# A layer with 32 routed experts on one core: two scatter sums, gate/up products in half columns, four experts loaded ahead, denser slot tables, large loads moved

## The chip, the cores and the metric

The kernel runs on one core of a Trainium2 chip. The metric is the device time of one execution in microseconds (us), the median of several runs. The engines are TensorE (PE; its weight loads are listed as PEld), VectorE (DVE), ScalarE (ACT), GpSimd (POOL) and SyncE (SP), which here only issues transfers.

## What is computed

A post-norm layer over 2048 tokens of 512 features, float32: `x1 = layernorm(x + attention(x))`, then `layernorm(x1 + moe(x1))`. Attention has 32 heads of 16 features in 8 groups with shared keys and values, over 2 sequences of 1024. The part behind it, cut down:

```
logits = x @ gate_w.T                      # 32 experts in 8 groups
keep the 3 groups with the highest maximum, others to 0; softmax; the best 6 experts, weights * 16
pos = running count of tokens per expert;  valid = pos < 96
xb[e, pos] = x[token]                      # 96 slots per expert
g, u = split(xb[e] @ w_gate_up[e])         # 512 -> 2 * 352
yb[e] = (silu(g) * u) @ w_down[e]          # 352 -> 512
out[token] = sum over its 6 slots of weight * yb   +   shared expert (512 -> 2 * 704 -> 512)
```

## The kernel before

Every engine has its program written out by hand, with semaphores between them; SP's and POOL's transfers are issued in program order. The stages:

**Projections and attention.** `attend_*` runs 16 units (a sequence and a group of 4 heads), each with 16 steps: the first 8 for the unit's first half of queries, the next 8 for the second. TensorE computes transposed scores of a unit (L812), weighs values (L795), and at the same time streams plain scores of what comes next (L753), of which VectorE takes row maxima (L870). GpSimd splits the maxima in three bfloat16 parts (`split_max`, L422 to L431), and SP writes them as rows of the operand `Qa` (`max_to_rows`, L378). TensorE waits for these rows ahead of step 0 and step 8 of a unit. In SP's `attend_sync` the order per unit is: the previous unit's second output (`store_o`, L661), the operands of the unit after next (`load_unit`, L637 and L640), the maxima for this unit's second half, this unit's first output, the maxima for the next unit's first half. Ahead of all units stand nine large loads for later stages (L666 to L676): `Wo`, its bias, the shared expert's weights.

**Mix and routing.** Output projection, layernorm, `x1` stored twice by ScalarE's queue (`x1_rows` for gathers and `total` as the sum to which experts add), logits (L998, four column tiles of 32 in float32), then `route_vector`: a chain of small VectorE operations that picks experts and counts positions.

**Shared expert and slot tables.** `shared_*` runs 4 blocks of 512 tokens with 6 steps each: five steps of a gate and an up product (L1264, a half step of 4 float32 products of 512 columns each, that is 8 records), and a last one with both remainders in one product (L1254). VectorE multiplies (`shared_hidden`, L1358; L1351 and L1353 for the remainders). Between them the slot tables are built: for 4 experts (`GE`) one-hot matrices on VectorE (`onehots`, L1324, one buffer for 4 experts), products with token facts on TensorE (`slot_parts`, L1299), a copy, and a small product (`slot_table`, L1315). The table of 4 experts is made every two steps, the last at step 22 of 23; at step 23 VectorE turns the table into slot sources, destinations and weights (`slot_rows`, L1378 to L1397).

**Experts.** 32 experts, four sets of buffers (`GR`). SP loads the weights of an expert (`load_wgu`, L1405, 1408 KB; `load_wd`, L1409 and L1410, 512 and 192 KB): experts 0 and 1 ahead of the loop, all others behind the last shared product and the tables. GpSimd gathers the 96 rows of an expert (L1458) and adds its output to `total` with an accumulating indirect transfer (L1476), each of which waits for the one before. TensorE's order for expert e is: gate/up of e+1 (L1514), transposes of the rows of e+2 (L1503), down product of e (L1524). ScalarE and VectorE work between them (L1548, L1555, L1573, L1584).

**Finish.** TensorE computes the shared expert's down product (L1608, L1612, the latter in two row tiles); VectorE adds it to `total`, read back, and normalises each tile of 128 tokens (L1632 to L1643).

Of the kernel before, what the change touches and what calls it, by code (L numbers as in the profile page):

```python
# [28 lines left out]
P = 128  # L29
# [24 lines left out]
FT = [(0, 128), (128, 128), (256, 96)]  # L54
# [4 lines left out]
SLOT_EXPERTS = 2  # L59
GE = 4  # L60
FIRST_TABLE_STEP = 6
# [8 lines left out]
def build(nc, x, Wq, bq, Wk, bk, Wv, bv, Wo, bo, gate_w, w_gate_up, w_down, ws_gate_up, ws_down, out):  # L70
# [8 lines left out]
    total = nc.dram_tensor("total", (T + C, H), F32).ap()  # L79

    with ExitStack() as ctx:
# [40 lines left out]
        zero_part = sb("zero_part", [C, H // 8], F32, low)  # L122
# [81 lines left out]
        wgu += [sb(f"wgu{k}", [P, HC, 2 * I], F32, st6) for k in range(2, GR)]  # L204
        wd += [sb(f"wd{k}", [P, len(FT), H], F32, st6) for k in range(2, GR)]
# [3 lines left out]
        e_out = [sb(f"e_out{k}", [C, H], F32, st6) for k in range(2)]  # L209
        st6.close()  # L210


        st5 = ExitStack()
        f_in = [sb(f"f_in{n}", [P, FP, H], F32, st5) for n in range(TT // FP)]
# [97 lines left out]
        spare_stored = sem("spare_stored")  # L312

# [3 lines left out]
        cols_ready = sem("cols_ready")  # L317
        gathered = [sem(f"gathered{k}") for k in range(GR)]
# [7 lines left out]
        scattered = sem("scattered")  # L326

        f_loaded = [sem(f"f_loaded{n}") for n in range(TT // FP)]
        f_pre = sem("f_pre")
        f_stats = sem("f_stats")  # L330
# [323 lines left out]
        def attend_sync(sp):  # L654
# [11 lines left out]
            sp.dma_start(Wo_sb[:], Wo.rearrange("(c p) n -> p c n", p=P)).then_inc(w2_loaded, 16)  # L666
            sp.dma_start(bo_bc[:], bo.rearrange("(a n) -> a n", a=1).broadcast_to([P, H])).then_inc(w2_loaded, 16)
            full = SI // P
            for col, off, n in ((0, 0, full * P), (full * P, SI, full * P), (2 * full * P, full * P, TAIL),
                                (2 * full * P + TAIL, SI + full * P, TAIL)):  # L670
                sp.dma_start(wsgu[:, :, col:col + n],
                             ws_gate_up[:, off:off + n].rearrange("(c p) n -> p c n", p=P)).then_inc(w2_loaded, 16)
            sp.dma_start(wsd[:, 0:full, :],
                         ws_down[0:full * P, :].rearrange("(c p) n -> p c n", p=P)).then_inc(w2_loaded, 16)
            for row in (0, TAIL):
                sp.dma_start(wsd[row:row + TAIL, full, :], ws_down[full * P:SI, :]).then_inc(w2_loaded, 16)  # L676


            def emit(u, buf, _):
# [386 lines left out]
        def mix_scalar(act):  # L1066
# [7 lines left out]
            for b in range(NB):  # L1074
                for k in range(2):
# [30 lines left out]
                    for rows in (x1_rows, total):  # L1106
                        act.dma_start(rows[blk * BLK:(blk + 1) * BLK, :].rearrange("(t p) h -> p t h", p=P),
                                      x1_out[k][:]).then_inc(x1_stored[k], 16)
# [5 lines left out]
        def route_masks(pool):  # L1114
# [18 lines left out]
            pool.dma_start(total[T:T + C, :].rearrange("p (a n) -> p a n", a=8),  # L1133
                           zero_part[:].rearrange("p (a n) -> p a n", a=1).broadcast_to([C, 8, H // 8])).then_inc(spare_stored, 16)
# [8 lines left out]
        def route_vector(dve):  # L1143
# [65 lines left out]
            link(nc.vector.tensor_tensor(tile_cum[:], tile_cum[:], tile_count[:], ALU.subtract))  # L1209
            dve.wait_ge(pos_done, 1)  # L1210
# [38 lines left out]
        def gate_up(pe, blk, f):  # L1249
# [7 lines left out]
            else:  # L1257
                if step == 1:
                    pe.wait_ge(s_silu, 1)
                for dst, off, done in ((gate_bank(blk, f), 0, s_gate), (up_bank(blk, f), (NSF - 1) * P, s_up)):  # L1260
                    if step == 1 and off > 0:
                        pe.wait_ge(s_hidden, 3)
                    for c in range(HC):
                        last = nc.tensor.matmul(dst, wsgu[:, c, off + f0:off + f0 + P], x1T[blk][:, c, :],  # L1264
                                                start=(c == 0), stop=(c == HC - 1))
                    last.then_inc(done, 1)

        def shared_tensor(pe):
            pe.wait_ge(x1T_kept, TT + 2)
            pe.wait_ge(pre_done, TT + 2 * BT)  # L1270
            for blk in range(NBLK):
                for f in range(AHEAD if blk == 0 else 0, NSF):
                    step = NSF * blk + f
                    gate_up(pe, blk, f)
                    if step == AHEAD + 1:
                        route_tensor(pe)
                    if step in TABLE_STEPS:
                        slot_parts(pe, TABLE_STEPS.index(step))
                    if step - 1 in TABLE_STEPS:
                        slot_table(pe, TABLE_STEPS.index(step - 1))  # L1280

        def table_experts(step):

            n = SLOT_EXPERTS * (step - FIRST_TABLE_STEP)
            return range(n, n + SLOT_EXPERTS) if 0 <= n < E else ()

        TABLES_MADE = FIRST_TABLE_STEP + E // SLOT_EXPERTS

        TABLE_STEPS = [FIRST_TABLE_STEP + 2 * g + 1 for g in range(E // GE)]

# [49 lines left out]
        def shared_scalar(act):  # L1340
            for blk in range(NBLK):
                for f in range(NSF):
                    if blk > 0 or f > AHEAD:
                        shared_silu(act, blk, f)
                    if NSF * blk + f in TABLE_STEPS:
                        keep_parts(act, TABLE_STEPS.index(NSF * blk + f))

# [12 lines left out]
        def shared_vector(dve):  # L1360
            for blk in range(NBLK):
                for f in range(NSF):
                    step = NSF * blk + f
                    if step == TABLES_MADE + 1:
                        slot_rows(dve)
                    made = table_experts(step + 1)
                    hidden_first = f == NSF - 1 or (len(made) > 0 and made[0] % GE == 0)
                    for e in () if hidden_first else made:
                        onehots(dve, e)
                    if step > AHEAD + 1:  # L1370
                        shared_hidden(dve, blk, f)
                    for e in made if hidden_first else ():
                        onehots(dve, e)
# [24 lines left out]

        SLOT_STEPS = 7
# [23 lines left out]
        def experts_sync(sp):  # L1423
            def emit(e, k, r):
                if known(e, 0, 1):
                    return
                if not known(e, 2, 3):
                    sp.wait_ge(e_up, e - GR + 1)
                load_wgu(sp, e, k)
                if not known(e, 2, 3):  # L1430
                    sp.wait_ge(e_down, e - GR + 1)
                load_wd(sp, e, k)

            sp.wait_ge(s_gate, NSF * NBLK)
            sp.wait_ge(table_done, E // GE)
            sp.wait_ge(hot_ready, E)
            by_rounds(sp, emit)

        def experts_pool(pool):
# [19 lines left out]
            def columns(e, k):  # L1461

                if not known(e, *range(GR)):
                    pool.wait_ge(e_scaled, e - GR + 1)
                    pool.wait_ge(scattered, 16 * (e - GR + 1))
# [4 lines left out]
            def add(e, k):  # L1470
                pool.wait_ge(e_scaled, e + 1)
                pool.wait_ge(cols_ready, 2 * e + 2)
                if not known(e, 0):
                    pool.wait_ge(scattered, 16 * e)
                settle(pool)
                pool.indirect_dma_start(total, bass.IndirectOffsetOnAxis(ap=dst_i[k][:, 0:1], axis=0), e_out[k % 2][:], None,  # L1476
# [250 lines left out]
```

## Time and profile before

| | us |
|---|---|
| median of 3 runs (1415.62 to 1416.55) | 1416.04 |
| the profiled execution | 1417.6 |
| its span, first to last instruction | 1415.9 |
| TensorE busy in the span | 1359.2 (96%) |
| VectorE, ScalarE, GpSimd busy | 861.3, 654.2, 212.2 |
| moved by transfers | 157.72 MB, mean 111 GB/s |

A busy time says that an instruction was running, not that the engine was at its best: matmuls are pipelined. The granted clock of TensorE is given as a share of full speed; it has two levels, 1.2 and 2.4 GHz, so 0.61 over a stretch is mostly the lower one. The DMA share is the mean busy share of the 16 DMA engines, and can pass 1 where transfers overlap.

### The profile page before, as it was taken

What the parts mean: (1) busy time and instruction counts of PE and PEld (TensorE: products, weight loads), DVE (VectorE), ACT (ScalarE), POOL (GpSimd) and SP (SyncE); (2) the same over time, 40 slices, a digit from 0 to 9 for tenths busy, and PEclk for the clock granted to TensorE, in tenths of its full rate; (3) what the DMA queues carried; (4) which work ended last, traced back from release to release, by engine and by line L of the source; (5) the groups of instructions that cost most, each with busy time, mean ns of one, the idle gap of its engine ahead of it and who ended that gap; (6) DMA issues with size and microseconds to landing.
All of it is one profiled execution on the core that took longest, in us unless ns stands there. A gap on an engine that the chain in (4) does not pass through costs nothing.

```text
span 1415.9 us, 32739 instructions
## 1 busy us (share of the span) xinstructions
PE 1359.2 (96%) x13401; PEld 682.9 (48%) x13401; DVE 861.3 (61%) x997; ACT 654.2 (46%) x1297; POOL 212.2 (15%) x381
## 2 busy tenths in 40 slices
PE   8998799999999999999999988999997999999997
PEld 4544344444444444444434334444446787878543
DVE  3587688888888888888888343586541111111154
ACT  2225577777777777777777741211110111101000
POOL 1112310000000000000002405000002333333100
PEclk9999899999999999999999999999998999999999
DMA  5437111111011110111112326311007999999321
GB/s 183 136 95 213 30 44 46 38 45 34 22 45 46 38 45 14 41 45 38 49 50 75 100 77 236 119 62 62 1 0 225 315 324 328 326 333 314 91 113 59
DMA packets 90585, 157.72 MB, mean 111 GB/s; under 512 B 11536, under 2 KB 33168, under 8 KB 90464
## 3 DMA queue, kind: packets, MB, share of 16 engines
q1 hardware_dynamic: 78240, 130.58, 29.3%
q0 software_dynamic: 5696, 12.78, 4.1%
q10 hardware_dynamic: 6528, 12.58, 2.4%
q8 instruction: 96, 1.57, 0.5%
q14 instruction: 25, 0.20, 0.0%
HBM read 119.93 MB, written 35.59 MB: 110 GB/s over the span
## 4 chain that ended last, share of the span: by engine, by line
PE 86%; DVE 4%; ACT 3%; DMA 3%; issue 2%; SPq 2%; POOL 0%; DVEq 0%; POOLq 0%
PE pair L795 16%; PE pair L812 14%; PE pair L753 13%; PE pair L1514 11%; PE pair L1264 8%; PE pair L1524 6%; PE pair L1608 5%; PE pair L509 4%; PE pair L974 4%; ACT probs L894 2%; ACT o_sb L884 1%; PE pair L490 1%; PE pair L1503 1%; DMA Qa<-max_split 1%; PE pair L1612 1%
## 5 line engine op out<-in xcount | busy, mean ns | idle before, releaser
L870 DVE TENSOR_REDUCE rowmax<-pair 128x1 f32<-128x1024 f32 x512 | 603.1, 1218 | 86.6 <-PE pair L753 74.9
L894 ACT ACTIVATE probs<-pair 128x512 f32<-128x512 f32 x1024 | 535.5, 602 | 164.8 <-PE pair L812 163.5
L812 PE MATMUL pair<-Qa,Ka 99*32 99x512 bf16 x4096 | 406.0, 380 | 14.0 <-DMA Qa<-max_split 13.4
L753 PE MATMUL pair<-Ka,Qa 96*32 96x512 bf16 x3904 | 391.3, 381 | 0.2 <-DVE rowmax L870 0.2
L795 PE MATMUL pair<-probs,V_unit 128*32 128x512 f32 x2048 | 267.1, 595 | 5.6 <-ACT probs L894 2.5
L812 PEld LDWEIGHTS pair<-Qa,Ka 99*32 99x32 bf16 x4096 | 115.8, 97 | 173.4 <-ACT probs L894 77.3
L753 PEld LDWEIGHTS pair<-Ka,Qa 96*32 96x32 bf16 x3904 | 110.1, 96 | 177.4 <-DVE rowmax L870 82.4
L1514 PEld LDWEIGHTS pair<-xgT,wgu 128*128 128x128 f32 (+1 forms) x1536 | 165.9, 186 | 16.9 <-issue 15.3
L1514 PE MATMUL pair<-xgT,wgu 128*128 128x96 f32 (+1 forms) x1536 | 165.6, 269 | 1.2 <-ACT xgT L1548 1.2
L1264 PE MATMUL pair<-x1T,wsgu 128*128 128x512 f32 x320 | 144.6, 607 | 2.0 <-DVE s_hid L1358 2.0
L1555 ACT ACTIVATE e_sig<-pair 128x192 f32<-128x192 f32 x32 | 10.6, 331 | 222.8 <-PE pair L1514 222.8
L1573 DVE TENSOR_TENSOR e_hid<-e_sig,pair 128x192 f32<-128x192 f32 x32 | 11.3, 354 | 160.0 <-ACT e_sig L1557 160.0
L1264 PEld LDWEIGHTS pair<-x1T,wsgu 128*128 128x128 f32 x320 | 60.9, 195 | 75.9 <-issue 72.9
L422 POOL CAST max_split<-max_full 16x128 bf16<-16x128 f32 x32 | 9.0, 282 | 589.4 <-DVE max_full L875 589.4
L795 PEld LDWEIGHTS pair<-probs,V_unit 128*32 128x32 f32 x2048 | 60.7, 109 | 63.6 <-ACT probs L894 35.8
L1524 PE MATMUL pair<-wd,e_hid 128*96 128x512 f32 (+1 forms) x192 | 87.6, 592 | 0.0
L1476 POOL DMA_INDIRECT total<-e_out,dst_i x32 | 46.6, 1455 | 152.1 <-DMA total<-e_out,dst_i 110.9
L1608 PE MATMUL pair<-wsd,s_hid 128*128 128x512 f32 x144 | 64.1, 596 | 0.0
L974 PE MATMUL pair<-Wo_sb,num 128*128 128x512 f32 x128 | 60.9, 615 | 2.0 <-DVE pre L1046 2.0
L1584 DVE TENSOR_SCALAR e_out<-pair,w_col 96x512 f32<-96x512 f32 x32 | 23.9, 747 | 61.4 <-PE pair L1524 61.4
L509 PE MATMUL pair<-xT,Wq_sb 128*128 128x512 f32 x128 | 59.0, 593 | 0.0
L1324 DVE TENSOR_TENSOR onehot<-iota_c,slot_of 128x1536 bf16<-128x1536 bf16 x32 | 54.1, 1754 | 0.2
(163 smaller groups left out, 838.7 us busy)
## 6 DMA issues: line engine op xcount, KB each, us to landing
wgu<-in_L_ffn_w_gate_up SPq DMA_DIRECT2D x32, 1408.0 KB, 10.1
wd<-in_L_ffn_w_down SPq DMA_DIRECT2D x32, 512.0 KB, 5.0
o_raw<-o_sb SPq DMA_DIRECT2D x32, 256.0 KB, 2.1
q_parts<-qk_split SPq DMA_DIRECT2D x48, 128.0 KB
Qa<-q_parts SPq DMA_DIRECT2D x32, 192.0 KB
wd<-in_L_ffn_w_down SPq DMA_DIRECT2D x32, 192.0 KB, 6.5
Qa<-q_parts SPq DMA_DIRECT2D x32, 128.0 KB
num<-o_raw SPq DMA_DIRECT2D x16, 256.0 KB
```

What stands on the lines that cost most here:

```text
L509: last = nc.tensor.matmul(job_bank(blk, j), w[:, c, :], xT[k][:, c, :], start=(c == 0), stop=(c == HC - 1))
L753: mm = nc.tensor.matmul(pair[n % 2][c:c + 32, half * 512:(half + 1) * 512], Qa[buf][0:KR, qb, h, qt * P + c:qt * P + c + 32], Ka[buf][0:KR ...
L795: last = nc.tensor.matmul(bank(7)[32 * h:32 * h + 32, :], V_unit[buf][:, kt, :], probs[s % 2][:, h, :], start=(kt == 0), stop=(kt == QT - ...
L812: mm = nc.tensor.matmul(bank(4 + (buf + n) % 3)[c:c + 32, :], Ka[buf][0:KM, kt * P + c:kt * P + c + 32], Qa[buf][0:KM, qb, h, :], start=Tr ...
L870: nc.vector.tensor_reduce(rowmax[qb][:, n:n + 1], tile[:], AX.X, ALU.max).then_inc(s_reduced, 1)
L894: nc.scalar.activation(probs[s % 2][:, h, :], bank(4 + (buf + n) % 3), ACT.Exp).then_inc(exp_done, 1)
L974: mm = nc.tensor.matmul(bank(t % 2), num[k][:, c, t * P:(t + 1) * P], Wo_sb[:, c, :], start=(c == 0), stop=(c == HC - 1))
L1264: last = nc.tensor.matmul(dst, wsgu[:, c, off + f0:off + f0 + P], x1T[blk][:, c, :], start=(c == 0), stop=(c == HC - 1))
L1324: nc.vector.tensor_tensor(onehot[:, :, e % GE, :], iota_c[:], col.broadcast_to([P, TT, C]), ALU.is_equal)\
L1514: last = nc.tensor.matmul(bank(b0)[0:fn, f * C:(f + 1) * C], wgu[k][:, c, off + f0:off + f0 + fn], xgT[k % 2][:, c, :], start=(c == 0), st ...
L1524: last = nc.tensor.matmul(bank(5 + k % 2)[0:C, :], e_hid[k % 2][0:fn, f, :], wd[k][0:fn, f, :], start=(f == 0), stop=(f == len(FT) - 1))
L1608: nc.tensor.matmul(bank(DOWN_BANKS[t % 8]), hid(blk, f)[:, tok], wsd[:, f, :], start=(f == 0), stop=False)
```

## The change

- **Two sums.** `total` becomes two arrays. Even experts add to the first, which starts as `x1`, odd ones to the second, which is cleared by a new transfer of 4 MB of zeros (`clear_total`). Each has its own semaphore, so a scatter waits for the one two experts earlier. `e_out` has 4 buffers instead of 2. In the finish both are read, and VectorE adds them (one more operation per tile).
- **Half columns.** A gate or up product of 128 columns becomes two of 64, in the two halves of the array (`tile_position` 0 and 64), alternating. 352 columns become 6 pieces, the last of which repeats 32 columns; the down weights get 32 rows of zeros in that place (cleared once by VectorE), and their third piece comes in two transfers.
- **Four ahead.** Experts 2 and 3 are loaded too before the loop, as soon as the tables are made; their buffers lie elsewhere.
- **Denser tables.** A step is counted as two half steps (11 per block: five times gate and up, and the last). `slot_parts` stands at half steps 13, 16, ... 34, also between a gate and an up product; `slot_rows` at 36. One product of the first block (`shared_hidden(dve, 0, 4)`) is done earlier in the routing chain.
- **Loads moved.** The nine large loads go from ahead of unit 0 to behind the transfers of unit 0, and `clear_total` follows them.

```
-FT = [(0, 128), (128, 128), (256, 96)]
+FT = [(0, 128), (128, 128), (256, 128)]
+PIECES = [(0, 0), (1, 64), (2, 128), (3, 192), (4, 256), (5, 288)]
-FIRST_TABLE_STEP = 6
+FIRST_PARTS = 13
+PARTS_EVERY = 3
...
+            def clear_total():
+                sp.wait_ge(spare_zero, 1)
+                sp.dma_start(total[1][0:T, :].rearrange("(p r) (a n) -> p (r a) n", p=P, a=2),
+                             zero_part[:].rearrange("p (a n) -> p a n", a=1).broadcast_to([P, 2 * T // P, H // 2]))\
+                    .then_inc(zero_stored, 16)
+
+            def load_later_weights():
...
+                if first:
+                    load_later_weights()
+                    clear_total()
...
+            shared_hidden(dve, 0, AHEAD + 2)
             dve.wait_ge(pos_done, 1)
...
+            sp.wait_ge(table_done, E // GE)
+            sp.wait_ge(hot_ready, E)
+            sp.wait_ge(spare_stored, 32)
+            sp.wait_ge(zero_stored, 16)
+            for k in range(2, GR):
+                load_wgu(sp, k, k)
+                load_wd(sp, k, k)
...
-                    gate_up(pe, blk, f)
+                    gate_up(pe, blk, f, lambda: tables_tensor(pe, HALVES * blk + 2 * f))
...
+                    tables_tensor(pe, HALVES * blk + min(2 * f + 1, HALVES - 1))
...
+        HALVES = 2 * NSF - 1
+        PARTS_AT = [FIRST_PARTS + PARTS_EVERY * g for g in range(E // GE)]
+        ROWS_AT = PARTS_AT[-1] + 2
...
-            sp.dma_start(wd[k][0:FT[2][1], 2, :], src[2 * P:I, :]).then_inc(wd_loaded[k], 16)
+            sp.dma_start(wd[k][0:64, 2, :], src[2 * P:2 * P + 64, :]).then_inc(wd_loaded[k], 16)
+            sp.dma_start(wd[k][96:P, 2, :], src[2 * P + 64:I, :]).then_inc(wd_loaded[k], 16)
...
-                pool.indirect_dma_start(total, bass.IndirectOffsetOnAxis(ap=dst_i[k][:, 0:1], axis=0), e_out[k % 2][:], None,
-                                        compute_op=ALU.add).then_inc(scattered, 16)
+                pool.indirect_dma_start(total[k % 2], bass.IndirectOffsetOnAxis(ap=dst_i[k][:, 0:1], axis=0), e_out[k][:], None,
+                                        compute_op=ALU.add).then_inc(scattered[k % 2], 16)
...
-                    for f, (f0, fn) in enumerate(FT):
+                    for f in range(len(FT)):
                         for c in range(HC):
-                            last = nc.tensor.matmul(bank(b0)[0:fn, f * C:(f + 1) * C], wgu[k][:, c, off + f0:off + f0 + fn],
-                                                    xgT[k % 2][:, c, :], start=(c == 0), stop=(c == HC - 1))
+                            for i, f0 in PIECES[2 * f:2 * f + 2]:
+                                row = i % 2 * 64
+                                last = nc.tensor.matmul(bank(b0)[row:row + 64, f * C:(f + 1) * C],
+                                                        wgu[k][:, c, off + f0:off + f0 + 64], xgT[k % 2][:, c, :],
+                                                        start=(c == 0), stop=(c == HC - 1), tile_position=(0, row))
...
+                nc.vector.tensor_tensor(row, f_two[t // FP][:, t % FP, :], row, ALU.add).then_inc(f_sum, 1)
```

## Rows read from the trace of the kernel before

**Rows 1.** Stretches (us): engines busy (x instructions), granted PEclk, DMA share, GB/s

```profile
149.00:154.00 5.00, 5.00 (x48) 1.93 (x52) 1.32 (x2) 2.15 (x4) 0.00 (x0) 0.57 0.01 3
...
915.00:919.00 4.00, 4.00 (x7) 1.56 (x6) 3.69 (x25) 0.49 (x1) 0.00 (x0) 0.64 1.03 380
923.00:927.00 4.00, 4.00 (x11) 1.73 (x10) 3.83 (x6) 0.00 (x0) 0.00 (x0) 1.00 1.04 409
...
1074.00:1084.00 10.00, 9.03 (x54) 8.56 (x52) 0.19 (x1) 1.18 (x4) 1.57 (x5) 0.61 1.01 314
...
1100.00:1300.00 200.00, 200.00 (x1496) 160.64 (x1495) 32.28 (x76) 21.22 (x75) 71.90 (x126) 1.00 1.04 326
```

**Rows 2.** The chain that ended last, in the expert loop: start us, us, what

```profile
1131.38 4.91 PE pair L1514 x48
1136.29 0.33 PE pair L1503 x4
1136.62 2.58 PE pair L1524 x6
...
1329.07 8.58 PE pair L1608 x20
```

**Rows 3.** Weight loads of one expert by shape: xcount | busy us, mean ns

```profile
L1514 PEld LDWEIGHTS pair<-xgT,wgu 128*128 128x128 f32 x31 | 3.6, 192 | 0.2 <-issue 0.2
L1514 PEld LDWEIGHTS pair<-xgT,wgu 128*96 128x96 f32 x16 | 1.5, 165 | 0.0
```

**Rows 4.** Time to landing: the gate/up weights (L1405), and a scatter's median

```profile
DMA to landing us min/median/max: 6.0/10.1/14.8
...
total<-e_out,dst_i POOLq DMA_INDIRECT x32, 6.9
```

**Rows 5.** Attention units 0 to 2: SP's issues, GpSimd's last split, TensorE's wait, L676's landing

```profile
119.29 0.41 SPq L666 DMA_DIRECT2D Wo_sb<-in_L_attn_Wo  x1
...
130.53 2.93 SPq L676 DMA_DIRECT2D wsd<-in_L_ffn_ws_down  x2
...
138.64 1.86 SPq L378 DMA_DIRECT2D Qa<-max_split  x3
...
167.33 2.90 SPq L378 DMA_DIRECT2D Qa<-max_split  x3
...
210.61 2.75 SPq L378 DMA_DIRECT2D Qa<-max_split  x3
...
131.17 0.42 POOL L431 TENSOR_TENSOR max_split<-max_rest,max_split 16x128 bf16<-16x128 f32 x1 [0.18 <-POOL max_split L428]
...
148.97 0.62 PE L812 MATMUL pair<-Qa,Ka 99*32 99x512 bf16 x4 [12.02 <-DMA Qa<-max_split]
...
DMA to landing us min/median/max: 9.1/9.4/9.7
```

**Rows 6.** Start of the shared products, their end, and the first expert, in order of time

```profile
943.07 14.00 PE L1264 MATMUL pair<-x1T,wsgu 128*128 128x512 f32 x32 [2.01 <-DVE s_hid L1358]
...
1062.60 3.68 PE L1254 MATMUL pair<-x1T,wsgu 128*128 128x512 f32 x8
...
1067.65 0.42 DVE L1353 TENSOR_TENSOR s_hid<-s_sig,pair 64x256 f32<-64x256 f32 x1
...
1073.41 0.88 PE L1503 MATMUL pair<-ident,xg 96*128 96x96 f32 x4 [7.13 <-DMA xg<-x_rows,src_i]
...
1074.86 8.41 PE L1514 MATMUL pair<-xgT,wgu 128*128 128x96 f32 x48 [0.58 <-ACT xgT L1548]
```

**Rows 7.** The chain around the logit products in column tiles

```profile
902.26 1.01 PE pair L998 x32
903.27 3.65 PE pair L974 x8
```

**Rows 8.** VectorE: one-hots by shape (xcount | busy, mean ns); the last pair's first addition

```profile
L1324 DVE TENSOR_TENSOR onehot<-iota_c,slot_of 128x1536 bf16<-128x1536 bf16 x32 | 54.1, 1754 | 0.2
...
1407.69 0.69 DVE L1632 TENSOR_TENSOR f_in<-pair,f_in 128x512 f32<-128x512 f32 x1 [4.21 <-PE pair L1612]
```

More of the change, by code:

```diff
@@ L317, in build @@
         cols_ready = sem("cols_ready")
+        gap_clear = sem("gap_clear")
         gathered = [sem(f"gathered{k}") for k in range(GR)]
@@ L325, in build @@
         e_scaled = sem("e_scaled")
-        scattered = sem("scattered")
+        scattered = [sem(f"scattered{a}") for a in range(2)]
         f_loaded = [sem(f"f_loaded{n}") for n in range(TT // FP)]
         f_pre = sem("f_pre")
+        f_sum = sem("f_sum")
         f_stats = sem("f_stats")
@@ L1259, in gate_up, with gate_up_half @@
                     pe.wait_ge(s_silu, 1)
[L1260 to L1266, printed above, removed]
+                gate_up_half(pe, blk, f, gate_bank(blk, f), 0, s_gate)
+                between()
+                if step == 1:
+                    pe.wait_ge(s_hidden, 3)
+                gate_up_half(pe, blk, f, up_bank(blk, f), (NSF - 1) * P, s_up)
+        def gate_up_half(pe, blk, f, dst, off, done):
+            for c in range(HC):
+                last = nc.tensor.matmul(dst, wsgu[:, c, off + f * P:off + f * P + P], x1T[blk][:, c, :],
+                                        start=(c == 0), stop=(c == HC - 1))
+            last.then_inc(done, 1)
         def shared_tensor(pe):
@@ L1342, in shared_scalar @@
                 for f in range(NSF):
[L1343 to L1346, printed above, removed]
+                    for half in range(HALVES * blk + 2 * f, HALVES * blk + min(2 * f + 2, HALVES)):
+                        if half == HALVES * blk + 2 * f and (blk > 0 or f > AHEAD):
+                            shared_silu(act, blk, f)
+                        if half in PARTS_AT:
+                            keep_parts(act, PARTS_AT.index(half))
         def shared_hidden(dve, blk, f):
@@ L1360, in shared_vector @@
         def shared_vector(dve):
+            made = 0
             for blk in range(NBLK):
-                for f in range(NSF):
-                    step = NSF * blk + f
-                    if step == TABLES_MADE + 1:
+                for half in range(HALVES):
+                    now = HALVES * blk + half
+                    f = half // 2
+                    if now == ROWS_AT:
                         slot_rows(dve)
[L1366 to L1370, printed above, removed]
+                    group = (now - FIRST_PARTS + PARTS_EVERY - 1) // PARTS_EVERY
+                    if 0 <= group < E // GE:
+                        left = GE * (group + 1) - made
+                        here = left if now in PARTS_AT else min(left, 2 if half % 2 > 0 else 1)
+                        for e in range(made, made + here):
+                            onehots(dve, e)
+                        made += here
+                    if NSF * blk + f > AHEAD + 2 and (half % 2 > 0 or f == NSF - 1):
                         shared_hidden(dve, blk, f)
-                    for e in made if hidden_first else ():
-                        onehots(dve, e)
         def slot_rows(dve):
@@ L1625, in finish_vector @@
         def finish_vector(dve):
-            dve.wait_ge(scattered, 16 * E)
+            for a in range(2):
+                dve.wait_ge(scattered[a], 16 * (E // 2))
             for t in range(TT):
@@ L1646, in finish_scalar @@
         def finish_scalar(act):
-            act.wait_ge(scattered, 16 * E)
+            for a in range(2):
+                act.wait_ge(scattered[a], 16 * (E // 2))
             for t in range(TT):
```

121 lines of the change are left out of this document (66 added, 55 removed).

## The prediction

> **What bounds the kernel now.** I read the stages first, then the chain of work that ended last, then the queues. Each stage is bound by something else.
>
> In the expert loop TensorE never rests: 200.00 of 200 us busy at full clock [rows 1]. The chain there is one pattern per expert: 4.91 us of gate/up products (48 records: 24 float32 products, two passes each), 0.33 of transposes, 2.58 of down products, 7.82 in all [rows 2]. The reader should see that the 4.91 is set by weight loads. A pass moves only 96 columns, and four passes of that length, the transposes, take 0.33, so 0.0825 each; 48 would be 3.96. But the loads keep the load path busy throughout: 3.6 us for 31 loads of 128 columns, 1.5 for 16 of 96 [rows 3]. These sums carry the tail of a last load; the spacing that fits 4.91 is 0.112 for 128 columns and 0.085 for 96 (32 x 0.112 + 16 x 0.085 = 4.94).
>
> The DMA engines are just as full there: share 1.04 at 326 GB/s, where weights alone went at 409 [rows 1]. By the sizes issued an expert needs 1408 + 512 + 192 KB of weights, 192 KB gathered and 192 scattered, 2.556 MB; in 7.82 us that is 327 GB/s. TensorE sets the pace, and the transfers only just keep up. The scatters form a third chain, in which each waits for the one before to land, 6.9 us after its issue [rows 4].
>
> Outside the loop TensorE has four holes: 12.02 us in attention unit 0, 2.01 at the start of the shared products, 7.13 before the first expert [rows 5, 6], and the first expert's products at a granted clock of 0.61, 8.41 us instead of 4.91 [rows 1, 6].
>
> **Half columns.** A pair of 64-column products goes to two halves of the array. This shape is not in the trace. The nearest are the logit products, four 32-column tiles in float32: 32 records of 128 moving columns in 1.01 us [rows 7]. A pass of 128 columns takes 0.0825 x 128/96 = 0.11 us by itself, so 32 in turn would need 3.5: tiles do load and multiply side by side. Eight groups of four at 0.11 make 0.88; the other 0.13 is the entry into the tiles. So a pair of 64-column passes should cost what one moving pass of 96 columns costs, 0.0825, the load of 64 columns (about half of 0.112) being hidden behind it: 48 pairs, 3.96. If two loads go in turn, 0.112 - 2 x 0.027 = 0.058 each (0.027 per 32 columns, from 0.112 to 0.085), 96 cost 5.57. I take 3.96, as the logit rows are nearest.
>
> Entry and exit are new. Entry: 0.13 by the logits. Exit: the eight full-width records after them take 3.65; in a steady stream 20 such records take 8.58 [rows 2], so 8 take 3.43: 0.22. Each comes once per expert, 0.35; the small transposes behind the exit should wait a little less than those full products, so I take 0.32. The Trainium skill has a rule against this edit in TensorEngine Tiling (Array Packing), Key Properties: changing the tiling mode drains the engine. The trace agrees, with the 0.13 and 0.22 us; without a drain the loop would gain 32 x 0.32 = 10.2 more.
>
> Expert: 3.96 + 0.32 + 0.33 + 2.58 = 7.19. Loop before, from the first gate/up at 1074.86 to the first product behind the experts at 1329.07 (last row of [rows 2]): 254.2. After: 32 x 4.28 + 31 x 0.33 + 32 x 2.58 + 0.7 for the copy ahead of expert 1 = 230.5, with the first expert at full clock (its idle time ahead falls to some 2 us, and the 2.01 us hole was followed by 32 records in 14.00 us, full speed [rows 6]). **-23.7**. The down products have 128 instead of 96 rows in their third piece: no time, since columns are moved, not rows.
>
> **Two sums, four outputs.** With 6.9 us to land and the next issue behind that, a single chain would bind at 7.19; two chains have 14.4. So this edit is worth nothing alone and is the cover for the first. The scatter work in the engines is the same.
>
> **Transfers in the loop.** At 7.19 the demand is 356 GB/s. A load is issued about three periods ahead (21.6 us) and lands after 10.1 [rows 4], 11.5 of slack; two more experts lie ready at the start, so little backlog opens the loop. If the engines cannot exceed 326 GB/s, an expert costs them 7.84, they fall behind by 0.65 in each of 27, 17.6, and 11.5 to 14 of it is covered: 4 to 6 lost. At 356 nothing. If contention of two scatters lowers them to 310, 8.25 per expert: 28 minus 13, 15 lost. I take **+3.5**. The third piece of the down weights in two transfers adds an issue of some 0.35 us per expert to SP, which waits for TensorE anyway.
>
> **Tables and start.** The tables of 4 experts now come every 3 half steps from half step 13, so the last is made at 35 of 43; eight half steps of 3.5 us (32 records, four halves, 14.00 [rows 6]) remain, 28 us. In them fall the slot rows, all four gathers and the loads of experts 2 and 3. VectorE has 4 x 1.754 of one-hots [rows 8] plus one or two products of 0.7 in 10.6 us or more: it fits, with little to spare. Before, the last shared product ends at 1066.3 and the first gate/up starts at 1074.86, 8.6 later [rows 6]. After, the last hidden product still has to end (1068.07, 1.8 later), then transpose, copy and hand-over, 1.45 at the slow clock before (1073.41 to 1074.86), say 1.1: 2.9. **-5.7**. The hidden product put ahead of the position wait removes the 2.01 hole: **-2.0**.
>
> **Loads moved back, and the new clearing.** Now SP issues nine large loads from 119.29 to 133.46 and only then unit 2's operands and, at 138.64, the maxima for the second half of unit 0, although these were ready at 131.59 [rows 5]. TensorE waits 12.02 for them. With them moved behind unit 0 this goes: issued at 131.6, the maxima have 5.3 us until 136.95, when TensorE came for them (148.97 - 12.02). With the clock (0.57 for 5 us behind the stall [rows 1], at most 2.2, I take 1.4) that is -13.4. But SP is in order, and what it issues lands behind what it issued earlier: those maxima, all issued by 140.50, freed TensorE 8.5 us later. Behind unit 0, from 167.33 + 2.90 - 13.4 = 156.8, stand now the same nine loads plus a new store of 4.19 MB of zeros in pieces of 1 KB. Before, the last load landed 9.1 us after an issue near 132.9 [rows 5], 22.7 after the first issue. The zeros take 11 us at the 380 GB/s of the x1 stores [rows 1], up to 22 if a 1 KB piece costs what their 2 KB piece does; nearer the first, 13. All has landed at 192.5; then come an output store, unit 3's operands (5.2 us to issue, 133.46 to 138.64) and the maxima for the second half of unit 1, some 3 more: 195. These are needed one unit after 148.97: 43.3 (167.33 to 210.61) and the 1.4, so 193.7, less 13.4 is 180.3. A new stall of 15 (10 to 26; 0 if neither SP nor the order of landing holds them up), which brings the slow clock back. Net **+3.0**.
>
> **Tail.** VectorE adds the two sums, one more operation of 0.7 us per tile [rows 8]. VectorE idles 4.21 us ahead of a pair of tiles, which covers two additions, except that of the last tile, which VectorE reaches straight from its partner with no product to wait for: **+0.7**. 4 MB more are read, behind a TensorE busy to the end.
>
> Sum: +3.0 - 2.0 - 5.7 - 23.7 + 3.5 + 0.7 = -24.2. The profiled execution took 1417.6 (span 1415.9), 1.6 above the median 1416.04; 1393.4 on its scale, **1392** as a median.
>
> **Rivals.**
> - The moved loads do no harm: zeros drain fast or the maxima pass them. For it: 1 KB pieces may be cheap. Against: the 8.5 us of unit 0. The attention gives -13.4 instead of +3.0: 1376. Chance 0.16.
> - Transfers become the bound at 310 GB/s: 1404. For it, the share of 1.04 already; against, weights alone reach 409. Chance 0.13.
> - Half-column loads go in turn (5.57 + 0.32 instead of 4.91): the loop gains nothing, 32 x 0.98 lost. 1392 + 32 x (5.89 - 4.28) - 3.5 = 1440, slower. It decides from about 5.1 us per expert for the pairs with both switches, where 32 times the excess over 4.28 has used up the 24 and the 3.5. Against it the logit rows. Chance 0.06.
> - Remainder (a late one-hot that stalls the shared products, the stall in unit 1 near 26): 1400 to 1417, 0.05.
>
> **How the numbers follow.** The forecast has 0.60, its own range 1383 to 1402 (stall 10 to 24, transfers 0 to 8). For 8 in 10 I add the first two rivals in part: 1374 to 1407. A difference of 0.2% (2.8 us) is about what a measurement can tell. Faster 0.90, within 0.2% 0.03, slower 0.07.
>
> **What would show it.** Per expert 96 gate/up records in about 4.0 us and 7.2 in all; no wait of one scatter for the one before; loads of experts 2 and 3 near 1036; first expert within 3.5 us of the last shared product and at full clock; no stall in unit 0, one of 10 to 24 us on the maxima in unit 1; waits for weights at most at the loop's end. Wrong would make it pairs spaced over 0.1 us, a stall for weights over 10 us, or unit 1 without a stall.

## The result and the profile after

The changed kernel took 1397.1 us, the median of four executions from 1394.09 to 1399.0, against 1415.83 for the kernel before beside it: a ratio of 0.9865 with a 95% interval of 0.9846 to 0.9885, that is 1.35% less. The forecast was 1392 with a range of 1374 to 1407. The profiled execution took 1394.09 (span 1392.4) where the sum had given 1393.4 on the scale of the profile. So the sum over the trace came out within 0.7 us, and the median 5 us above the forecast.

First the expert loop, in the chain of work that ended last (start us, us, what). These rows answer to [rows 2]; the first row after the experts is the finish, behind the dots.

```profile
1126.18 4.11 PE pair L1557 x96
1130.30 0.48 PE pair L1544 x4
1130.78 2.58 PE pair L1570 x6
...
1304.83 8.58 PE pair L1654 x20
```

An expert takes 4.11 + 0.48 + 2.58 = 7.17 us where it took 7.82. The 48 pairs of half columns now take 4.11 instead of 4.91, and the transposes behind them 0.48 instead of 0.33: the exit from the half-column tiling stands in front of them.

Stretches of the same profile (columns as in [rows 1]): behind the stall in unit 1, the start of the loop, 200 us of the loop, and 50 us in its second half.

```profile
195.00:200.00 5.00, 4.35 (x44) 1.68 (x48) 1.23 (x1) 1.82 (x4) 0.00 (x0) 0.62 0.02 3
1069.00:1077.00 8.00, 7.38 (x126) 7.08 (x128) 0.52 (x2) 0.96 (x3) 0.93 (x1) 0.79 0.18 40
1100.00:1300.00 200.00, 196.43 (x2904) 142.41 (x2901) 34.17 (x81) 24.62 (x83) 75.48 (x132) 1.00 1.04 327
1200.00:1250.00 50.00, 48.01 (x698) 34.49 (x694) 8.11 (x20) 6.22 (x21) 19.82 (x35) 1.00 1.05 344
```

Before, TensorE was busy for all of the 200 us from 1100 to 1300. Now it rests 3.57 of them, nearly all in the second half, while the DMA share stays above 1. What it rests for can be seen in its timeline, here at the end of the shared products, at the start of the loop, and at one later expert (start us, us, engine, line, what, and in brackets the idle time before and what ended it).

```profile
1062.53 3.60 PE L1285 MATMUL pair<-x1T,wsgu 128*128 128x512 f32 x8
...
1067.91 0.55 PE L1544 MATMUL pair<-ident,xg 96*128 96x96 f32 x4 [1.78 <-DVE s_hid L1387]
1069.04 5.83 PE L1557 MATMUL pair<-xgT,wgu 128*64 128x96 f32 x96 [0.58 <-ACT xgT L1594]
...
1213.22 4.18 PE L1557 MATMUL pair<-xgT,wgu 128*64 128x96 f32 x96 [0.48 <-issue]
```

The 7.13 us hole ahead of the first expert [rows 6] is 1.78. The waits of the later experts have no engine as releaser ("issue" is time for which the profile shows no cause). The landing of the gate/up weights (L1447; minimum, median, maximum in us) says what is late; in [rows 4] it was 6.0/10.1/14.8.

```profile
DMA to landing us min/median/max: 6.1/16.0/18.1
```

Last, SP's issues from attention unit 0 into unit 1, and the product that waits for them (the rows that answer to [rows 5]).

```profile
167.82 2.60 SPq L694 DMA_DIRECT2D wsd<-in_L_ffn_ws_down  x2
170.47 0.62 SPq L679 DMA_DIRECT2D total<-zero_part  x1
171.49 12.04 SPq L672 DMA_DIRECT2D o_raw<-o_sb  x1
...
189.72 1.84 SPq L389 DMA_DIRECT2D Qa<-max_split  x3
...
195.65 0.62 PE L832 MATMUL pair<-Qa,Ka 99*32 99x512 bf16 x4 [14.39 <-DMA Qa<-max_split]
```

The stall of 12.02 us in unit 0 is gone, and one of 14.39 stands in unit 1. SP itself was held: the output store behind the zeros, an issue of 0.37 us in unit 0 and 0.41 in unit 1's second half, took 12.04.

### The profile page after: what moved, and what is told of

Same layout as the page of the kernel before. It is cut to its first block, busy times and chain, and to the rows that moved or that the text cites. A ratio compares the mean times of both kernels' runs of the same rounds, so it can differ in the third digit from the quotient of the medians.

```text
span 1392.4 us, 35911 instructions
## 1 busy us (share of the span) xinstructions
PE 1333.9 (96%) x14937; PEld 647.3 (46%) x14937; DVE 872.8 (63%) x1017; ACT 656.0 (47%) x1297; POOL 213.4 (15%) x382
## 4 chain that ended last, share of the span: by engine, by line
PE 85%; DVE 5%; SPq 3%; ACT 3%; issue 2%; DMA 2%; POOL 0%; DVEq 0%; POOLq 0%
PE pair L815 16%; PE pair L832 14%; PE pair L773 13%; PE pair L1557 10%; PE pair L1299 8%; PE pair L1570 6%; PE pair L1654 5%; PE pair L520 4%; PE pair L994 4%; ACT probs L914 2%; PE pair L1544 1%; SPq L672 1%; ACT o_sb L904 1%; PE pair L501 1%; PE pair L1285 1%
## 5 line engine op out<-in xcount | busy, mean ns | idle before, releaser
L1557 PEld LDWEIGHTS pair<-xgT,wgu 128*64 128x64 f32 x3072 | 129.7, 138 | 29.1 <-issue 27.6
L1557 PE MATMUL pair<-xgT,wgu 128*64 128x96 f32 x3072 | 135.4, 249 | 4.7 <-issue 3.3
L1570 PE MATMUL pair<-wd,e_hid 128*96 128x512 f32 x192 | 87.6, 593 | 0.0
## 6 DMA issues: line engine op xcount, KB each, us to landing
total<-zero_part SPq DMA_DIRECT2D x1, 4096.0 KB, 18.2
```

The source lines that it names most:

```text
L1557: last = nc.tensor.matmul(bank(b0)[row:row + 64, f * C:(f + 1) * C], wgu[k][:, c, off + f0:off + f0 + 64], xgT[k % 2][:, c, :], start=(c = ...
L1570: last = nc.tensor.matmul(bank(5 + k % 2)[0:C, :], e_hid[k % 2][0:fn, f, :], wd[k][0:fn, f, :], start=(f == 0), stop=(f == len(FT) - 1))
```

## The experiments

**Where executions of one kernel differ.** The changed kernel once more, without an edit.

> The changed kernel as it is, once more, to see where its executions differ (1394.1 to 1399.0 us so far, while the kernel before stays within 1.2). Theory: from expert 18 on the gate/up products start only when their weights land (loop of 235.8 us from the first gate/up to the first finish product in the execution of 1394.1, 4.4 of it such waits), and the rate of the transfers differs from execution to execution: a profiled execution of another time differs by the same amount in that loop, and by less than 0.7 everywhere else. Rival: the difference lies in the stall of attention unit 1 (14.39 us), which also depends on transfers. Median 1396 to 1398, spread again 3 to 5 us.

Six executions took 1390.03 to 1403.93, median 1395.56; the kernel before, beside them, 1412.61 to 1418.37 in eleven. The spread of 13.9 us is far above the 3 to 5 expected. The profiled execution took 1394.12, as the first time, so the question where they differ is not answered by this run. Its trace repeats the first: a stall of 14.13 in unit 1, a loop of 236.1 from the first gate/up to the first finish product.

**The zeros moved alone.**

```
                 if first:
                     load_later_weights()
-                    clear_total()
...
             load_wd(sp, 1, 1)
+            clear_total(sp)
```

> Only the 4 MB of zeros move, from behind the nine loads in attention unit 0 to the shared stage, behind the loads of expert 1, where the transfer engines rest. Theory: the zeros hold SP itself, whose next issue (the output store) took 12.04 us; without them unit 3's operands go out from about 172 and the maxima at about 178, landing near 182, where TensorE needs them at 181.3 (195.65 less 14.39). The stall of unit 1 falls from 14.39 to 0 to 3 and the lost clock behind it comes back: 12 to 16 us less than the changed kernel, 1381 to 1385. Rival 1: the nine loads alone hold the maxima; the stall stays above 8 and the time above 1389. Rival 2: the zeros collide with the shared stage's loads and cost there 2 us or more of what unit 1 gives back.

Measured: 1388.86, ratio 0.9811 (0.979 to 0.9832), a median 6.7 us below the changed kernel's beside it and above the expected range; the profiled execution took 1382.55, 11.5 less than the changed kernel's. The stall is 4.12, a little above the 0 to 3 expected. SP's timeline and the waiting product:

```profile
169.44 0.38 SPq L672 DMA_DIRECT2D o_raw<-o_sb  x1
...
175.88 1.84 SPq L389 DMA_DIRECT2D Qa<-max_split  x3
...
183.86 0.62 PE L825 MATMUL pair<-Qa,Ka 99*32 99x512 bf16 x4 [4.12 <-DMA Qa<-max_split]
```

With no zeros ahead of it the same output store is issued in 0.38 us, and the maxima leave 14 us earlier. What is left of the stall belongs to the nine loads and unit 3's operands in front of the maxima: the last maxima were issued at 177.1 and freed TensorE only at 183.86. With the loads in two parts this rest goes too, as the last version below shows. In the shared stage the zeros cost under 1 us: the shared products start 10.8 us earlier than in the changed kernel and end 10.1 earlier (rival 2 falls).

**The nine loads back ahead of unit 0, the zeros left.**

```
+            load_later_weights()
+
             def emit(u, buf, _):
...
                 if first:
-                    load_later_weights()
                     clear_total()
```

> The nine large loads go back to ahead of unit 0, the zeros stay behind unit 0. Theory (the stall of unit 1 needs both, loads and zeros, in one place): the 12.0 us stall of unit 0 returns, and the zeros alone, issued near 168 with some 40 us until the next maxima are needed, stall nothing: the attention is 2 to 3 us shorter than in the changed kernel, 1393 to 1396. Rival: the zeros alone hold SP and its queue for more than 20 us; unit 1 keeps a stall of 5 us or more beside that of unit 0, and the time is 1400 or above.

Measured: 1393.14, ratio 0.9853 (0.9835 to 0.9872). Unit 0 stalls again, unit 1 does not:

```profile
148.42 0.62 PE L833 MATMUL pair<-Qa,Ka 99*32 99x512 bf16 x4 [11.31 <-DMA Qa<-max_split]
...
168.98 0.82 SPq L679 DMA_DIRECT2D total<-zero_part  x1
175.78 2.50 SPq L672 DMA_DIRECT2D o_raw<-o_sb  x1
```

The zeros alone hold nobody up: here the store behind them came 6 us later and took 2.50. The full stall of unit 1 needs loads and zeros in one place: the loads alone left 4.12 us of it, the zeros alone none. As the changed kernel has them, moving the loads is worth nothing, since the old order with one stall of 11.31 is no slower.

**Lighter transfers in the loop.**

```
-        def load_wd(sp, e, k):
+        def load_wd(sp, e, k, first=False):
...
-            sp.dma_start(wd[k][:, 0:2, :], src[0:2 * P, :].rearrange("(c p) n -> p c n", p=P)).then_inc(wd_loaded[k], 16)
+            if first:
+                sp.dma_start(wd[k][:, 0:2, :], src[0:2 * P, :].rearrange("(c p) n -> p c n", p=P)).then_inc(wd_loaded[k], 16)
```

> Leaves out, from expert 4 on, the transfer of the first 256 rows of the down weights (512 of some 2556 KB of transfers per expert; those rows are taken from the expert whose buffers they were). Theory (transfers bind from expert 18 on): the pitch stays at 7.17 us to the last expert, the loop shrinks by about 4.4 from 235.8 to 231.4, and the time to 1390 to 1393, with a spread of 1 us or less between executions. Rival: the longer pitch at the end is TensorE's own (its records there are 4.18 instead of 4.11 us): time and spread as in the changed kernel.

Measured: 1389.84, from 1389.0 to 1392.62, ratio 0.9827 (0.981 to 0.9843). The stretches of this kernel that answer to the changed kernel's:

```profile
1100.00:1300.00 200.00, 200.00 (x2915) 143.80 (x2912) 35.42 (x84) 24.56 (x83) 76.13 (x133) 1.00 0.85 258
1200.00:1250.00 50.00, 50.00 (x744) 36.22 (x740) 8.86 (x21) 6.16 (x21) 20.08 (x36) 1.00 0.93 283
```

TensorE has no hole left, the pitch is 7.17 to the last expert, and the loop from the first gate/up (1069.14) to the first finish product (1300.60) takes 231.5 instead of 235.8. So 4.3 us of the changed kernel's loop are waits for transfers. The spread is 3.6 us (1 or less was expected) against 13.9 of the changed kernel beside it. That fits a spread that comes from the transfers in the loop, and does not show it.

**Full columns again.**

```
-FT = [(0, 128), (128, 128), (256, 128)]
+FT = [(0, 128), (128, 128), (256, 96)]
...
-                            for i, f0 in PIECES[2 * f:2 * f + 2]:
-                                row = i % 2 * 64
-                                last = nc.tensor.matmul(bank(b0)[row:row + 64, f * C:(f + 1) * C],
-                                                        wgu[k][:, c, off + f0:off + f0 + 64], xgT[k % 2][:, c, :],
-                                                        start=(c == 0), stop=(c == HC - 1), tile_position=(0, row))
+                            last = nc.tensor.matmul(bank(b0)[0:fn, f * C:(f + 1) * C], wgu[k][:, c, off + f0:off + f0 + fn],
+                                                    xgT[k % 2][:, c, :], start=(c == 0), stop=(c == HC - 1))
```

> Gate/up products in full columns as before (128, 128, 96), everything else as changed (two sums, four experts ahead, tables, loads, zeros). Theory: an expert takes 4.91 + 0.33 + 2.58 = 7.82 us again, the transfers keep up at that pace, and the loop from the first gate/up to the first finish product is about 254 instead of 235.8: 18 us more than the changed kernel's profiled 1394, 1410 to 1413. Rival: the shorter loop comes mostly from the other edits (the second sum, more experts ahead), and the time stays below 1403.

Measured: 1412.84, ratio 0.9982 (0.9972 to 0.9992). The expert is the old one to the digit:

```profile
1125.02 4.91 PE pair L1552 x48
1129.93 0.33 PE pair L1541 x4
1130.26 2.58 PE pair L1562 x6
```

The loop, from the first gate/up to the first finish product, is 252.6 us. All the other edits together are worth 2.3 us of median; the half columns, with the down weights' third piece that goes with them, bring the rest.

**One scatter chain.**

```
                 if not known(e, 0, 1):
                     pool.wait_ge(scattered[k % 2], 16 * (adds(k, r) - 1))
+                if not known(e, 0):
+                    pool.wait_ge(scattered[(k - 1) % 2], 16 * adds((k - 1) % GR, r if k else r - 1))
```

> Half columns and all else as changed, but each scatter waits for the one before, whichever sum it adds to. Theory: the chain then needs 6.9 us of landing and the hand-over to the next, 7.2 to 7.6 per expert, against TensorE's 7.17; the four output buffers take up a lag of three experts, so the loop loses at most 2 to 3 us: 1394 to 1398, and GpSimd's idle time before the scatters goes to scatters for nearly all experts. Rival 1: the chain binds like in the kernel before, 7.8 per expert: 8 us or more lost, above 1402. Rival 2: the scatters never wait, the second sum is worth nothing (time as the changed kernel, hardly a wait for a scatter).

Measured: 1412.07, ratio 0.9979 (0.9967 to 0.9992): the whole gain of the half columns is lost, rival 1. The first fence is from the chain that ended last: each row is one scatter, with its start on GpSimd and the time until it had landed. The second is TensorE's timeline.

```profile
1197.52 7.43 DMA total<-e_out,dst_i
...
1205.86 6.71 DMA total<-e_out,dst_i
...
1213.38 7.17 DMA total<-e_out,dst_i
```

```profile
1155.79 0.55 PE L1546 MATMUL pair<-ident,xg 96*128 96x96 f32 x4 [1.11 <-DMA xg<-x_rows,src_i]
...
1164.60 0.55 PE L1546 MATMUL pair<-ident,xg 96*128 96x96 f32 x4 [1.58 <-DMA xg<-x_rows,src_i]
...
1173.48 0.55 PE L1546 MATMUL pair<-ident,xg 96*128 96x96 f32 x4 [1.65 <-DMA xg<-x_rows,src_i]
```

From one issue to the next the chain needs 8.34 and 7.52 us here (8.3 on average over the first 26 scatters, 7.4 to 9.6): the landing and some 0.8 or more of hand-over on GpSimd. My expectation that the four output buffers take up the lag was wrong for a reason that the second fence shows: GpSimd works in order, and the gather of a later expert stands behind the waiting scatter. TensorE waits for gathered rows, 1.1 to 1.7 us at these three experts, and the loop is 253.2 us, 17.4 longer than the changed kernel's.

**Two exits and entries per expert.**

```
                 for b0, off in ((1 + k % 2, 0), (3 + k % 2, I)):
+                    if off > 0:
+                        between()
...
-                if not known(e, E - 1):
-                    ahead(up, e, k, r, 1)
-                if not known(e, E - 2, E - 1):
-                    ahead(turn, e, k, r, 2)
+                if known(e, E - 2):
+                    ahead(up, e, k, r, 1)
+                elif not known(e, E - 1):
+                    ahead(up, e, k, r, 1, lambda: ahead(turn, e, k, r, 2))
```

> The four transposes go between the gate and the up products of the next expert, so TensorE leaves and enters the half-column tiling twice per expert instead of once; the work is the same. Theory: one more exit and entry cost 0.3 to 0.35 us, the pitch of experts 3 to 17 goes from 7.17 to 7.5; as the transfers then lag less, the loop gains back the 4.4 us of waits and the time is 4 to 7 above the changed kernel's. Rival: changing the tiling costs nothing by itself (the 0.28 us between records belong to the transposes): the pitch stays within 0.1 of 7.17.

Measured: 1398.98, ratio 0.9885 (0.9868 to 0.9901).

```profile
1125.46 2.13 PE pair L1559 x48
1127.59 0.48 PE pair L1544 x4
1128.07 2.13 PE pair L1559 x48
1130.20 2.75 PE pair L1572 x6
```

The same work takes 7.49 instead of 7.17, at every expert up to the last but one, whose successor keeps its products in one run. One more pair of exit and entry costs 0.32 us. The pairs themselves keep their time (2.13 + 2.13 against 4.11, the difference being an entry), and whatever stands behind an exit is longer: the transposes 0.48 instead of 0.33, the down products 2.75 instead of 2.58. At this pitch TensorE waits for no weights any more, as expected: the loop is 241.0 us, 5.2 longer. The median is only 2 to 3 us above the changed kernel's; in the profiled execution TensorE came to the loop 3 us earlier. These lie in mix and routing, where the code is the same: the granted clock was 1.00 from 840 to 940, while the changed kernel's was 0.97 from 840 to 900 and 0.91 from 900 to 940, and the same 32 records of shared products took 13.91 us (from 912.55) against 15.69 (from 915.44). Why the clock fell in one execution and not in the other is open.

**Longer runs for the gate/up weights.**

```
-            sp.dma_start(wgu[k][:], src.rearrange("(c p) n -> p c n", p=P)).then_inc(wgu_loaded[k], 16)
+            sp.dma_start(wgu[k][:], src.rearrange("(p c) n -> p c n", p=P)).then_inc(wgu_loaded[k], 16)
...
-                    last = nc.tensor.transpose(bank(0)[:, c * C:(c + 1) * C], xg[k][:, c * P:(c + 1) * P], ident[0:C, 0:C])
+                    last = nc.tensor.transpose(bank(0)[:, c * C:(c + 1) * C],
+                                               xg[k][:].rearrange("r (p c) -> r c p", c=HC)[:, c, :], ident[0:C, 0:C])
```

> The gate/up weights of an expert are laid out with four successive rows per partition, so each partition's piece is one run of 11,264 bytes instead of four of 2,816; the transposes of the gathered rows take every fourth column to match. Theory (transfers bind from expert 18 on, and short pieces cost them): the weights land with time to spare to the end, the pitch stays at 7.17, and the time falls by 3 to 5 us, with a narrower spread. Rival 1: the length of the pieces does not matter; waits, time and spread as in the changed kernel. Rival 2: the strided transposes take longer by more than 0.1 us per expert and eat the gain.

Measured: 1396.95, ratio 0.9869 (0.9846 to 0.9892), as the changed kernel: rival 1 holds, and of rival 2 the longer transposes. (Here too the profiled execution came to the loop 3 us earlier, with a granted clock of 1.00 from 840 to 940; the loop itself is 239.6, 3.8 longer.)

```profile
1124.45 4.11 PE pair L1557 x96
1128.56 0.66 PE pair L1544 x4
1129.21 2.58 PE pair L1570 x6
```

The transposes that take every fourth column cost 0.66 instead of 0.48, a pitch of 7.34, and the weights are late at the end all the same (0.48 to 0.77 us an expert in the last four). Between 1200 and 1250 the loop moved 331 GB/s, against 344 in the changed kernel. The Trainium skill advises larger pieces for a kernel bound by transfers (Perfetto Trace Analysis, DMA Optimizations). From 2,816 to 11,264 bytes this run shows no gain, at a DMA share of 1.04.

**The version that the runs point to.** Zeros in the shared stage, and the nine loads in two parts around the maxima of unit 1's first half.

```
                 store_o(u, 0)
+                if first:
+                    load_later_weights(0)
                 if not known(u, UNITS - 1):
                     max_to_rows(sp, u + 1, 0, (buf + 1) % 3)
                 if first:
-                    load_later_weights()
+                    load_later_weights(1)
```

> The version that the experiments point to: the zeros in the shared stage as in the run before, and the nine large loads of unit 0 in two parts: the output weights, their bias and the first 1280 KB of the shared gate weights while SP waits for the maxima of unit 1's first half (it rests from about 140 to 153), the other six behind these maxima. Theory: SP then reaches the maxima of unit 1's second half some 3 us earlier (about 172), the queue is empty by then, and the stall of 4.12 us goes, with 1 to 2 us of clock behind it; the first part has landed before the maxima of unit 1's first half are issued, so no stall takes its place: 4 to 6 us less than with the zeros moved alone, a profiled time of 1376 to 1379, median 1378 to 1384. Rival: the first part delays the maxima of unit 1's first half, which have about 1.5 us to spare: a stall of 2 to 6 us there, and the time as with the zeros moved alone.

> The kernel with the zeros moved alone once more, on the same chip as the version with the loads in two parts, so that the two can be compared: as before, 1381 to 1391, median near 1387, a stall of 4.1 us in unit 1.

On one chip the two parts took 1378.9 (ratio 0.9748, 0.9731 to 0.9766) and the zeros moved alone 1384.86 (0.9803, 0.9788 to 0.9818; stall 3.86). The median is 6.0 us below that of the zeros alone, where 4 to 6 were expected. The profiled execution of the first took 1374.86, a little under the expected 1376 to 1379. Its stretch from the end of unit 0 through unit 1:

```profile
150.00:200.00 50.00, 49.70 (x750) 20.57 (x744) 44.12 (x41) 39.47 (x77) 16.74 (x16) 1.00 0.35 97
```

No stall on the maxima is left in units 0 and 1, and the clock stays at its upper level. This version is 36 us faster than the kernel before on that chip, and by the ratios (0.9748 against 0.9865) some 17 faster than the changed kernel.

## Why the prediction was right, and where it was not

The stages are taken from the two profiled executions, by the same marks: the first logit products behind the attention (848.31 before, 851.38 after; 1.07 of this was there already at TensorE's first wait for maxima, 115.95 and 117.02), the last shared product's end, the first gate/up, the first finish product, the end of the span.

| step | predicted | measured |
|---|---|---|
| projections, ahead of the edits | 0 | +1.1 |
| attention: loads moved, zeros | +3.0 | +2.0 |
| mix, routing, shared stage | -2.0 | -3.2 |
| last shared product to first gate/up | -5.7 | -5.7 (8.6 to 2.9) |
| expert loop with its transfers | -20.2 | -18.4 (254.2 to 235.8) |
| tail | +0.7 | +0.7 (86.8 to 87.6) |
| span | -24.2 | -23.5 |

That the span came out within 0.7 us is in part luck: the projections (1.1) and the loop (1.8) came out above the forecast, the attention (1.0) and the shared stage (1.2) below it.

**Half columns.** This step held. A pair runs at the pace of its moving pass (4.11 less an entry of 0.15, as the run with two exits and entries shows it, is 0.0825 for each of 48), the loads lie beside it, and entry and exit cost 0.30, half each (0.32 predicted, with 0.13 for the entry): predicted 7.19, measured 7.17. The rule of the Trainium skill that was weighed there, that a change of the tiling mode drains the engine (TensorEngine Tiling (Array Packing), Key Properties), agrees with that run: one more pair of changes costs 0.32 us. At the 0.30 of the changed kernel that is an estimated 10 us over 32 experts. The rival of loads in turn (5.57) falls.

**Two sums.** "Worth nothing alone and the cover for the first" fits the runs, but the price was too small, a miss that entered no term of the sum. I put the bound of one chain at about 7.2 us from its landing of 6.9; with that it would have cost next to nothing. It costs some 16 us (by the ratios, 0.9979 against 0.9865), since the landing itself is 6.6 to 8.7 under the faster loop, the hand-over is 0.8 or more, and the gathers queue behind it. The kernel before already showed the longer link, which the prediction did not use:

```profile
1131.53 0.75 DVE L1584 TENSOR_SCALAR e_out<-pair,w_col 96x512 f32<-96x512 f32 x1 [1.93 <-PE pair L1524]
...
1136.49 1.46 POOL L1476 DMA_INDIRECT total<-e_out,dst_i  x1 [3.70 <-DMA total<-e_out,dst_i]
```

The scaled output is ready at 1132.28 and its scatter goes out 4.21 us later, behind the scatter before it. So it went there from the third expert to the 28th, with delays of 2.4 to 5.0 us and 7.7 us on average from one scatter to the next. One chain could just keep up with TensorE's 7.82, and not with 7.17. In the changed kernel a scatter waits for no other:

```profile
1104.72 0.75 DVE L1630 TENSOR_SCALAR e_out<-pair,w_col 96x512 f32<-96x512 f32 x1 [1.94 <-PE pair L1570]
...
1106.31 1.46 POOL L1516 DMA_INDIRECT total<-e_out,dst_i  x1 [3.52 <-DMA total<-e_out,dst_i]
```

The bracket of the scatter names a transfer. But the scaled output is ready at 1104.72 + 0.75 = 1105.47, the issue follows 0.84 later (0.81 to 1.00 at all 32 experts), and with one chain too GpSimd needs some 0.8 from release to issue. The scatter two experts earlier had gone out 14 us before. Here the releaser in brackets is the event that came last by the profile, not the one waited for.

**Attention.** The place and the size of the new stall were right (15, measured 14.39), the way to it only in part. The prediction let the zeros hold the queue until they had drained, and everything behind them land late. In the trace SP could not issue: 12.04 us in the store behind the zeros, after which unit 3's operands took 5.5 and the maxima landed 2.7 to 4.5 after their issue. The zeros landed 18.2 after theirs, 188.7, against 192.5 forecast. So it is in part luck that the 195 forecast for the maxima lies so near the 195.65 at which TensorE went on. That an issue can be held on its own engine, not only its landing, is what I had not priced. The rival that the moved loads do no harm would have given 1376; the version with both moved apart is profiled at 1374.86.

**Transfers.** Predicted 3.5 of waits at the loop's end, measured 4.3 against the run with lighter transfers, whose 231.5 us (with a slow first expert, see below) stand beside the 230.5 of the sum. The course was the one described: the weights' landing grew from 6.1 to 18.1 us until nothing was left in hand, at the nineteenth of 32 experts; from there the pitch is 7.24 to 8.0. The rate reached 344 GB/s between 1200 and 1250, between the 326 and the 356 of the two bounds. What fills the engines is not bytes alone. The queues of that stretch (packets, MB, share of 16 engines):

```profile
q1 hardware_dynamic: 6231, 14.56, 82.9%
q0 software_dynamic: 1167, 2.63, 22.6%
```

The gathers and scatters (q0) are 15% of the bytes and take 21% of the engines' busy time.

**Start of the loop.** The 2.9 us came out, but "the first expert at full clock" failed: its products took 5.83 us, not 4.11, at a granted clock of 0.79 over the stretch, the mixture of the lower level and the upper; 1.7 us. With the nine loads ahead of unit 0 the first expert's pitch was 5.24 instead of 6.89, with the same 1.78 hole in front of it. Why the clock fell in one and not in the other is open.

**The median.** Of the numbers that make up the forecast, the last was furthest out: I put the median 1.6 us below the profiled time, as with the kernel before. The changed kernel's profiled execution was its fastest, 3.0 below its median. The two make 4.6 of the 5 us between 1392 and 1397.1. The kernels whose TensorE waits for no transfer in the loop varied less (full columns 4.2 us over ten executions, lighter transfers 3.6 over five) than the changed kernel (13.9 over six); where the time of a slower execution goes was not seen in any trace. One place where executions can differ is shown above: the clock in mix and routing, worth 3 us between runs with the same code there.

## What to carry to other kernels

Two edits can each be worth next to nothing and some 16 us together. The half columns need the second scatter chain: with one chain they brought nothing (1412.07 against 1412.84 for full columns and two chains). The second chain was not run by itself, but with full columns one chain already held TensorE up nowhere (200.00 of 200 us busy, [rows 1]). So price each edit with the other undone, and see in the trace how long an output lies ready before its transfer goes out. A stage that TensorE bounds by a small margin over its transfers passes the bound on as soon as it is sped up; work out from the slack per period how many periods go by before it shows. Put a large store or load on an in-order queue only where nothing urgent is issued behind it for as long as it drains, and look for such a rest in the queue's own timeline: here some 17 us lay in where transfers stood, and no work was taken out.

## What was not expected of the hardware

- A store of 4 MB in pieces of 1 KB, behind some 5.8 MB of loads, held the next issue on SP for 12.04 us; with the loads elsewhere, and some 6 us between the two issues, for 2.50.
- A transpose that takes every fourth column of its input costs 0.045 us more each (0.66 against 0.48 for four).
- Runs of 11,264 bytes instead of 2,816 for the gate/up weights did not raise what the full transfer engines moved (331 against 344 GB/s).
